# One-hot expansion of a sorted edge list: one comparison of dst mod 128 with both half tables side by side, and a predicated choice

**Trace summary.** How to read it: one execution, slowest core, us unless ns; L and a number is a source line. 1 busy time by engine, 2 the same in 40 slices (tenths; PEclk the granted TensorE clock), 3 DMA queues, 4 the chain that set the end, 5 groups by cost and what they waited for, 6 DMA issues and landing times.

```text
span 8115.0 us, 314263 instructions
## 1 busy us (share of the span) xinstructions
PE 5377.4 (66%) x120519; PEld 4852.0 (60%) x120763; DVE 6996.4 (86%) x9588; ACT 5174.6 (64%) x12507; POOL 3479.2 (43%) x2217
## 2 busy tenths in 40 slices
PE   4410007888699999888899985664665665666664
PEld 3410007888677777777777775554555554655554
DVE  9899934444499999999999998998998888998988
ACT  6720111222288888888888888986666776666775
POOL 5610055777433333333333325553004786005886
PEclk8755558999877777777887775555665555665555
DMA  4000007999733333333333323333994223994223
GB/s 50 18 13 0 20 3 279 332 332 335 251 99 105 105 101 104 105 105 101 103 105 105 102 83 98 87 85 95 295 295 131 80 81 80 293 294 141 82 82 69
DMA packets 510505, 1064.67 MB, mean 131 GB/s; under 512 B 125620, under 2 KB 316404, under 8 KB 493268
## 3 DMA queue, kind: packets, MB, share of 16 engines
q1 hardware_dynamic: 376660, 781.87, 28.3%
q0 software_dynamic: 113856, 281.66, 14.2%
q10 hardware_dynamic: 19904, 0.13, 0.2%
HBM read 777.90 MB, written 285.50 MB: 131 GB/s over the span
## 4 chain that ended last, share of the span: by engine, by line
DVE 38%; issue 23%; PE 12%; DVEq 8%; ACT 7%; DMA 6%; POOL 4%; ACTq 3%; SPq 0%; POOLq 0%
DVE lane_hotb L1599 7%; PE ps L1004 4%; DMA dw_in<-dst_wide 4%; DVEq L1741 4%; PE ps L1110 3%; PE ps L1144 3%; DVE wide_hotb L1800 3%; DVE keys L1337 3%; DVE keys L1338 3%; DVEq L1603 2%; POOL found L581 2%; DVE acc L1608 2%; DVE whole L1692 2%; ACT apartb L856 2%; DVE mirr L1696 2%
## 5 line engine op out<-in xcount | busy, mean ns | idle before, releaser
L1110 PE MATMUL ps<-got,lane_hotb 128*128 128x48 bf16 x28128 | 1278.1, 215 | 866.5 <-DVE lane_hotb L1599 478.3
L1599 DVE TENSOR_TENSOR lane_hotb<-rel_all,iota_b 128x3584 bf16<-128x3584 bf16 x879 | 1774.2, 2019 | 12.8 <-ACT rel_all L869 7.8
L1110 PEld LDWEIGHTS ps<-got,lane_hotb 128*128 128x128 bf16 x28128 | 1169.2, 118 | 975.4 <-issue 496.2
L581 POOL DMA_INDIRECT got<-val_rows,dst_idx x586 | 1135.9, 1938 | 1351.4 <-DMA val_rows<-val_out 1078.7
L581 POOL DMA_INDIRECT xs_buf<-xd_rows,src_idx x488 | 877.0, 1797 | 1812.0 <-DVE mirr L1696 1666.5
L1800 DVE TENSOR_SCALAR wide_hotb<-sw_inb,slot_id 128x2048 bf16<-128x2048 bf16 x976 | 922.9, 1014 | 54.2 <-PE ps L1144 53.8
L1083 PEld LDWEIGHTS ps<-w2c,hid 128*128 128x128 f32 x7808 | 953.8, 199 | 13.6
L1083 PE MATMUL ps<-w2c,hid 128*128 128x32 f32 x7808 | 930.9, 279 | 19.4 <-issue 8.8
L1034 PEld LDWEIGHTS ps<-wide_tab,wide_hot 128*128 128x128 bf16 x23424 | 633.8, 102 | 513.0 <-DVE wide_hot L1593 484.7
L1004 PE MATMUL ps<-row_tab,dst_hot 128*128 128x32 bf16 x31488 | 815.7, 178 | 115.4 <-DVE dst_hot L1552 94.5
L861 ACT ACTIVATE lane_hotb<-apartb,ones 128x512 bf16<-128x512 bf16 x879 | 634.3, 722 | 393.2 <-PE ps L1110 377.8
(11 more groups left out here) (380 smaller groups left out, 10089.6 us busy)
## 6 DMA issues: line engine op xcount, KB each, us to landing
dw_in<-dst_wide SPq DMA_DIRECT2D x128, 1312.0 KB
xd_rows<-xd_out SPq DMA_DIRECT2D x128, 984.0 KB
sw_in<-src_wide SPq DMA_DIRECT2D x244, 512.0 KB, 4.7
sw_inb<-src_wide SPq DMA_DIRECT2D x244, 512.0 KB, 5.3
val_rows<-val_out SPq DMA_DIRECT2D x488, 192.0 KB, 4.2
sw_inb<-src_byte SPq DMA_DIRECT2D x244, 256.0 KB, 4.6
msg_rows<-msg_out SPq DMA_DIRECT2D x244, 200.0 KB, 2.5
got<-val_rows,dst_idx POOLq DMA_INDIRECT x586, 4.4
```

Source lines behind the costliest of these rows:

```text
L581: return pool.indirect_dma_start(out=into, out_offset=None, in_=table, in_offset=bass.IndirectOffsetOnAxis(index, 0))
L1110: last = mm(ps_sum[q][:, half * 3 * D:(half + 1) * 3 * D], lane_hot2[s][:, t, half * P:(half + 1) * P], got[q][:, at:at + 3 * D], start=t ...
L1599: return v.tensor_tensor(to.rearrange("p t (j k) -> p t j k", k=2), rel.unsqueeze(2).to_broadcast(shape), iota_b[:, :].rearrange("p (j k) ...
```

**Timings so far.**

| what | value |
|---|---|
| time, median of 3 runs | 8119.78 us (8115.28 to 8127.05) |
| the profiled execution's own time | 8116.68 us |
| its span | 8115.0 us |
| VectorE (DVE) busy | 6996.4 us, 86% |
| TensorE (PE) busy | 5377.4 us, 66% |
| ScalarE (ACT) busy | 5174.6 us, 64% |
| GpSimd (POOL) busy | 3479.2 us, 43% |
| DMA, mean over the span | 131 GB/s |

**Reference program.**

```python
xs, xd = (x[src], x[dst])          # rows of x for both ends of every edge
F_s = householder(reflection(xs, xd))
F_d = householder(reflection(xd, xs))
L_sd = -jnp.einsum('eki,ekj->eij', F_s, F_d)
...
out = x - zeros.at[src].add(msg_s) - zeros.at[dst].add(msg_d)   # then relu, layernorm, two GCN layers
```

**Modification.** The row's index is now `dst mod 128`, so that one comparison gives one one-hot matrix. Its product with the two half tables side by side (64 columns) puts both candidates into PSUM; ScalarE copies the lower half to SBUF, and VectorE overwrites it with the upper half by a predicated copy where bit 7 of `dst` was set. That bit is taken out beforehand for all rows, turned by TensorE and kept in SBUF as bytes. PSUM is used in units of 16 tiles, four units in turn. The index is stored a second time as bytes; of four rows three are loaded as bf16 and one as bytes, into four buffers; outputs have four buffers too.

```diff
-        dw_in = [sb(f"dw_in{e}", [P, WID], BF16, of=pc) for e in range(2)]
-        dst_hot = [sb(f"dst_hot{e}", [P, 2, WID], BF16, of=pc) for e in range(2)]
-        xd_out = [sb(f"xd_out{e}", [P, COLS, XW], of=pc) for e in range(2)]
+        dw_in = [sb(f"dw_in{k}", [P, WID], U8 if k == 3 else BF16, of=pc) for k in range(4)]
+        dst_hot = [sb(f"dst_hot{e}", [P, WID], BF16, of=pc) for e in range(2)]
+        xd_out = [sb(f"xd_out{k}", [P, COLS, XW], of=pc) for k in range(4)]
+        row_upper = [sb(f"row_upper{k}", [P, COLS], U8, of=pc) for k in range(4)]
...
+        ps_unit = [ps[:, u * 2 * BANK:(u + 1) * 2 * BANK].rearrange("p (t h c) -> p t h c", h=2, c=2 * D) for u in range(4)]
...
+            def load_wide(i, k):
+                rows = dst_byte_v if k == 3 else dst_wide_v
+                sp.dma_start(dw_in[k][:, :], rows[bass.ds((i * 4 + k) * WID, WID)].partition_broadcast(P)).then_inc(wide_got[k], 16)
+
+            def store_row(i, k):
+                sp.wait_ge(row_chosen, i * 4 + (k + 1))
+                sp.dma_start(xd_v[:, bass.ds(i * 4 + k, 1), :],
+                             xd_out[k][:, :, :].rearrange("p t c -> p (t c)").unsqueeze(1)).then_inc(xd_stored[k], 16)
...
+            with sp.Fori(1, P // 4 - 1) as i:
+                for k in range(4):
+                    sp.wait_ge(dhot_ready, i * 4 + (k + 1))
+                    load_wide(i + 1, k)
+                    store_row(i + (-1 if k == 0 else 0), (k - 1) % 4)
...
+            act.wait_ge(sorted_ready, 2)
+            act.activation(dst_perm_8[:, :, :], dst_perm[:, :, :], ACT.Copy).then_inc(bytes_ready, 1)
+            act.wait_ge(halves_done, 2)
+            for b, of in enumerate(ps_upper):
+                n = min(8, COLS - b * 8)
+                last = act.activation(upper[:, b * 8:b * 8 + n, :], of[:, 0:n, :], ACT.Copy)
...
+            def copy_row(i, k, more=True, warm=True):
+                for n, (c, d) in enumerate(UNITS):
+                    if n == 0 and warm:
+                        act.wait_ge(xd_stored[k], i * 16)
+                    if n == 0:
+                        act.activation(row_upper[k][:, :], upper[:, :, bass.ds(i * 4 + k, 1)].rearrange("p t o -> p (t o)"), ACT.Copy)
+                    act.wait_ge(unit_ready, i * 12 + (3 * k + n + 1))
+                    act.activation(xd_out[k][:, c:d, 0:2 * D], ps_unit[(3 * k + n) % 4][:, 0:d - c, 0, :], ACT.Copy).then_inc(unit_copied, 1)
                 if more:
+                    row_table(i, k + 2)
...
+            def expand_row(i, k, warm=True):
+                pe.wait_ge(dhot_ready, i * 4 + (k + 1))
+                pe.wait_ge(rtab_ready, i * 4 + (k + 1))
+                tab = row_tab[k % 2][:, :].rearrange("p (h s c) -> p s h c", h=2, s=3)
+                for n, (c, d) in enumerate(UNITS):
+                    if warm or 3 * k + n >= 4:
+                        pe.wait_ge(unit_chosen, i * 12 + (3 * k + n - 3))
+                    for t in range(c, d):
                         for part in range(3):
-                            at = (half * 3 + part) * 2 * D
-                            last = mm(ps_row[e][:, t, :], dst_hot[e][:, half, t * P:(t + 1) * P], row_tab[e][:, at:at + 2 * D],
-                                      start=half == part == 0, stop=half == 1 and part == 2)
-                last.then_inc(rowx_ready, 1)
+                            last = mm(ps_unit[(3 * k + n) % 4][:, t - c, :, :], dst_hot[k % 2][:, t * P:(t + 1) * P], tab[:, part, :, :],
+                                      start=part == 0, stop=part == 2)
+                    last.then_inc(unit_ready, 1)
...
-            step(v.tensor_scalar(other_i, place_i, 2 * P - 1, None, ALU.bitwise_and))
+            step(v.tensor_scalar(other_i, place_i, P - 1, None, ALU.bitwise_and))
...
+            step(v.tensor_copy(place_i, key[:, :]))
+            step(v.tensor_scalar(place_i, place_i, P, None, ALU.bitwise_and))
+            step(v.tensor_copy(half_perm[:, :, :].rearrange("p j e -> p e j"), place_i.rearrange("p (e j) -> p e j", j=COLS)))
+            dve.sem_inc(halves_done, 1)
...
+            for k in range(4):
+                last = v.memset(xd_out[k][:, :, :], 0.0)
+            last.then_inc(xd_cleared, 1)
+
+            def row_hots(i, k, warm=True):
+                dve.wait_ge(wide_got[k], i * 16 + 16)
                 if warm:
-                    dve.wait_ge(rowx_ready, i * 2 + (e - 1))
-                for half in range(2):
-                    last = v.tensor_scalar(dst_hot[e][:, half, :], dw_in[e][:, :], slot_id[:, half:half + 1], None, ALU.is_equal)
-                last.then_inc(dhot_ready, 1)
+                    dve.wait_ge(unit_ready, i * 12 + (3 * k - 3))
+                v.tensor_scalar(dst_hot[k % 2][:, :], dw_in[k][:, :], slot_id[:, 0:1], None, ALU.is_equal).then_inc(dhot_ready, 1)
+
+            def choose(i, k):
+
+                dve.wait_ge(unit_copied, i * 12 + (3 * k + 3))
+                dve.sem_inc(row_copied_seen, 1)
+                for n, (c, d) in enumerate(UNITS):
+                    last = v.copy_predicated(xd_out[k % 4][:, c:d, 0:2 * D],
+                                             row_upper[k % 4][:, c:d].unsqueeze(2).to_broadcast([P, d - c, 2 * D]),
+                                             ps_unit[(3 * k + n) % 4][:, 0:d - c, 1, :])
+                    last.then_inc(unit_chosen, 1)
+                dve.wait_ge(unit_chosen, i * 12 + (3 * k + 3))
+                dve.sem_inc(row_chosen, 1)
...
+            with dve.Fori(1, P // 4) as i:
+                for k in range(4):
+                    row_hots(i, k)
+                    choose(i, k - 1)
```

More of the change, by code:

```diff
@@ L92, in gnn_kernel @@
         dst_wide = dram("dst_wide", [P, WID], BF16)
+        dst_byte = dram("dst_byte", [P, WID], U8)
         xd_rows = dram("xd_rows", [P * CPR, CH * XW])
@@ L129, in gnn_kernel @@
         alone = sb("alone", [P, LW])
+        upper = sb("upper", [P, COLS, P], U8)
         b2_parts = sb("b2_parts", [P, 3, 2 * D], BF16)
@@ L191, in gnn_kernel @@
         dst_perm = sb("dst_perm", [P, COLS, P], BF16, of=pb)
+        dst_perm_8 = sb("dst_perm_8", [P, COLS, P], U8, of=pb)
+        half_perm = sb("half_perm", [P, COLS, P], BF16, of=pb)
         fore = sb("fore", [P, NW + 1], of=pb)
@@ L322, in gnn_kernel @@
         ps_wide = [ps[:, (2 + l) * BANK:(3 + l) * BANK] for l in range(2)]
-        ps_row = [ps[:, e * 3 * BANK:e * 3 * BANK + COLS * 2 * D].rearrange("p (t c) -> p t c", c=2 * D) for e in range(2)]
+        ps_unit = [ps[:, u * 2 * BANK:(u + 1) * 2 * BANK].rearrange("p (t h c) -> p t h c", h=2, c=2 * D) for u in range(4)]
+        ps_upper = [ps[:, b * BANK:(b + 1) * BANK].bitcast(BF16).rearrange("p (t c) -> p t c", c=P) for b in (0, 1, 2, 3, 6, 7)]
         ps_turn = ps[:, 0:LW * CH // 2].bitcast(BF16).rearrange("p (t c) -> p t c", c=P)
@@ L357, in gnn_kernel @@
         sorted_ready, sorted_stored = sem("sorted_ready"), sem("sorted_stored")
+        bytes_ready = sem("bytes_ready")
         cuts_ready, rear_summed = sem("cuts_ready"), sem("rear_summed")
@@ L368, in gnn_kernel @@
         dhot_ready, rtab_ready = sem("dhot_ready"), sem("rtab_ready")
-        rowx_ready, rowx_copied = sem("rowx_ready"), sem("rowx_copied")
-        xd_stored = [sem(f"xd_stored{e}") for e in range(2)]
-        dw_got = [sem(f"dw_got{e}") for e in range(2)]
+        unit_ready, unit_copied, unit_chosen = sem("unit_ready"), sem("unit_copied"), sem("unit_chosen")
+        row_copied_seen, row_chosen = sem("row_copied_seen"), sem("row_chosen")
+        halves_done = sem("halves_done")
+        xd_stored = [sem(f"xd_stored{k}") for k in range(4)]
         keys_got = sem("keys_got")
@@ L387, in gnn_kernel @@
         acc2_added = [sem(f"acc2_added{l}") for l in range(3)]
-        sw2_got = [sem(f"sw2_got{k}") for k in range(8)]
+        wide_got = [sem(f"wide_got{k}") for k in range(8)]
         whot2_ready = [sem(f"whot2_ready{l}") for l in range(2)]
@@ L411, in later @@
             return not isinstance(i, int) or i * 4 + q >= n
+        UNITS = [(c, min(c + 16, COLS)) for c in range(0, COLS, 16)]
+        assert len(UNITS) == 3
         by_lo = "(h l) c -> l h c"
@@ L417, in gnn_kernel @@
         key_v = key_rows.rearrange(flat).rearrange("(p t) -> p t", p=P)
-        dst_wide_v = dst_wide.rearrange(flat)
+        dst_wide_v, dst_byte_v = dst_wide.rearrange(flat), dst_byte.rearrange(flat)
         src_wide_v = src_wide.rearrange(flat)
@@ L461, in _ @@
             sp.dma_start(dst_wide, dst_perm[:, :, :].rearrange("p j e -> p (j e)")).then_inc(sorted_stored, 16)
+            sp.wait_ge(bytes_ready, 1)
+            sp.dma_start(dst_byte, dst_perm_8[:, :, :].rearrange("p j e -> p (j e)")).then_inc(sorted_stored, 16)
             sp.wait_ge(marks_put, 16 * MARKS)
@@ L466, in _ @@
             sp.dma_start(next_row[0:P - 1, 0:1], dst_list.rearrange("(p c) o -> p (c o)", p=P)[1:P, 0:1]).then_inc(lists_loaded, 16)
-            sp.wait_ge(sorted_stored, 32)
+            sp.wait_ge(sorted_stored, 48)
```

(95 more changed lines are left out.)

**After the run.** Change in run time: -1.4%.

The kernel takes 8009.3 us in the median (7998.2 to 8013.14) against 8123.3 us for the kernel before on the same chip (8115.28 to 8127.05): a ratio of 0.9859, 95% interval 0.9843 to 0.9874, or 114 us less. The profiled execution has a span of 8010.2 us.

The account below looks back on a forecast made before the run. The prediction took DMA engines to bound the row expansion; 73 us from fewer bytes and 20 to 30 from closed DMA gaps, against 10 to 20 us of added costs, gave about 80 us less: 8038 us, range 7975 to 8090.

Parts of the forecast that it names:

- The DMA engines are the limit: In the expansion of the 128 rows, about 930 us, DMA engines bound the time: busy 0.92 to 0.93 at 332 GB/s.
- Neither shortens the stage by itself: In the row expansion, halving TensorE's matmuls and VectorE's dropping one comparison of 1.59 us a row save no stage time alone.
- What counts is bytes: Row loads: one in four halved, 2132 KB a row with the store, 0.57 us less a row, 73 us over 128 rows.
- A further 20 to 30 us: Row loads issued four ahead instead of two close part of the DMA gaps, saving 20 to 30 us more.
- has room: GpSimd, 680.4 us busy with gathers in the row expansion, was taken to have spare time.
- stays near half busy: VectorE in the row expansion loses a 1.59 us comparison, gains predicated copies of about 2 us a row, its load hardly changing.
- should mostly hide: Upper halves and byte copy mostly hide in the wait for marks; with smaller packets and two more clears, 10 to 20 us.
- The rival, TensorE's clock falling as it goes half idle: Row expansion: granted clock falls from 0.91 to half, a row takes 8 us, kernel about 8230 us; slower given 0.06.

**Why the prediction was right, and where its reasons were not.**

The kernel became 1.41% faster, 8009.3 us after 8123.3 us. The main cause is that the loop no longer holds up the loads of the expansion's rows: the DMA engines move 389 GB/s in the stage instead of 332, VectorE's wait for loads fell from 508.6 to 0.2 us, and a row takes 5.65 us instead of 7.15. Of these 1.50 us, 0.36 are the halved load of one row in four (without it a row takes 6.01 us), and 1.14 are the rest of the change. What the total shows of that is capped by GpSimd's gathers of the sorted keys, which now end the stage: the last of them starts 99 us after the last row's store. The forecast of 8038 us, with 7975 to 8090, held the time, but by errors that partly cancel: the rows were out 189 us sooner, about twice the forecast 93 to 103 us (73 for bytes, 20 to 30 for gaps), and the wait for the gathers, which the forecast put at nothing, took 98 us back.

- **"The DMA engines are the limit", at 0.92 to 0.93 busy and 332 GB/s: wrong of the kernel before.** They were slowed by the loop, not the loop by them. The kernel before with nothing but four load buffers moved 375 to 377 GB/s and took 6.28 us a row, then limited by TensorE (198.4 us of 200 busy). A busy share of the DMA engines of 0.93 was not a ceiling on bytes.
- **What slowed the loads** was a ring. SyncE issues loads and stores in one order, and in the kernel before each load stood behind a store, that of the row three before, which waits for that row's matmuls and its copy out of PSUM. So a load wasn't issued as soon as the comparisons had freed its buffer; the account of the kernel before names only the comparisons. From the timeline of the kernel before, and SyncE's waits of 1300 to 1900 us (total us, times, longest):

```profile
1612.06 3.08 DVE L1552 TENSOR_SCALAR dst_hot<-dw_in,slot_id 128x5248 bf16<-128x5248 bf16 x2 [3.23 <-DMA dw_in<-dst_wide]
...
1616.48 1.36 ACT L714 ACTIVATE xd_out<-ps 128x512 f32<-128x512 f32 x3
1618.00 0.35 SPq L477 DMA_DIRECT2D xd_rows<-xd_out  x1
1618.55 0.34 SPq L473 DMA_DIRECT2D dw_in<-dst_wide  x1
...
1626.33 3.08 DVE L1552 TENSOR_SCALAR dst_hot<-dw_in,slot_id 128x5248 bf16<-128x5248 bf16 x2 [4.44 <-DMA dw_in<-dst_wide]
...
SPq L477 <- ACT xd_out L714: 497.0, 84, 8.1
```

  The comparisons free the buffer at 1615.14 us, the load goes out 3.4 us later, behind the store, its row is compared from 1626.33 us on, and that takes 3.1 us: 14.3 us for two rows, or 7.1 a row. All of SyncE's wait is for the copy (497.0 of 600 us), none for the comparisons.
- **"Neither shortens the stage by itself" (fewer matmuls, fewer comparisons): not borne out, though not tested alone.** With loads issued only two rows ahead the changed kernel kept 5.66 us a row and 384 to 388 GB/s, so the deeper queue isn't needed there. But in the changed kernel a load also stands ahead of the store that held it before. With two rows ahead SyncE's wait ahead of the load is now for the comparison:

```profile
SPq L486 <- DVE dst_hot L1593: 348.2, 106, 4.7
SPq L490 <- DVEq L1605: 103.3, 83, 3.0
```

  Shorter work, store order and four output buffers were not taken apart; more load buffers alone broke the ring too (6.28 us).
- **"What counts is bytes", 73 us for the halved load: right for a row, wrong in sign for the total.** Once the ring was broken, the rows followed their bytes (389 GB/s with byte rows, 391 to 393 without), and the byte rows made a row 0.36 us shorter. But with all rows loaded as bf16 the kernel took 7970.5 us, 39 us less (45 by the ratios to the kernel before, 0.9804 and 0.9859, intervals apart): the stage ends with the gathers, and a comparison of bytes, which holds them, takes 2.97 us instead of 1.6.
- **"A further 20 to 30 us" from loads four ahead: mis-sized.** Four load buffers alone, in the kernel before, had the rows out 100 us sooner (last store at 2062.7 instead of 2162.4 us).
- **GpSimd "has room": the step that failed on the other side.** Its 680.4 us of gathers left out the 164.9 us between them: together 845 us of a stage of about 930, with 85.2 us of waiting for rows. Once a row took 5.65 us, the gathers, four to a row, were on their own pace: 117 in 200 us, 1.71 us each, because a gather that meets a comparison of VectorE mostly lasts until just behind it. With half the gathers left out the kernel took 7911.4 us, so about 98 us were lost there. The pace falls with the time in comparisons: 109 in 200 us with two bf16 comparisons a row, 117 with one (bytes in one row of four), 129 with one bf16 comparison; the DMA share was 0.99 to 1.00 in all three, so the load on the DMA engines doesn't explain it.
- **VectorE "stays near half busy": low.** The predicated copies cost 1.8 us a row, as estimated (about 2), but with shorter rows and the byte comparisons its busy share rose from 0.44 to 0.64.
- **The new passes, which "should mostly hide": size right, place wrong.** Together with the clears and smaller packets they stood at 10 to 20 us, and the stage started 15.4 us later. VectorE's own wait for GpSimd's marks (99 indirect DMAs that write entries of two lists) took in its passes, but the cast that turns the upper halves into their order, 11.85 us long, stood beside a mark of 14.50 us where one takes 0.97, and the marks are what the stage waits for.
- **The rival, TensorE's clock falling as it goes half idle: did not happen.** The granted clock in the stage rose from 0.91 to 0.97, and to 1.00 without byte rows, while the matmul's busy share fell from 0.89 to 0.72 and 0.66. In the kernel after, TensorE's waits between 1300 and 1900 us are 2.1 us at most.

The page "SBUF — State Buffer" of the Trainium skill, section "🔬 SBUF: two separate sides", says that VectorE and GpSimd share a pair of ports that one instruction holds as a whole, so that GpSimd can't write the descriptors of its own DMAs while VectorE runs in certain fast modes. The traces agree in what they show: gathers of 0.94 us become 2.25 us beside a bf16 comparison of 1.59 us and 3.58 us beside one of bytes of 2.95 us, and stay at 0.94 us beside predicated copies out of PSUM. Which mode an instruction ran in, no row here shows.

What stays open: behind the stage the kernel after takes 5935.0 us of span and the kernel before 5948.6 us, though nothing there was changed. The other four kernels lie between 5929.5 and 5943.7 us; about 14 us of the 105 between the two profiled spans thus come from a part whose cause was not looked for. Whether the kernel before would have been as fast with its store moved behind the next load, and nothing else, no run shows. The two runs on the depth of the loads were made once each. How long the comparisons hold the gathers was read from traces and from the run without byte rows; a kernel with another form of comparison, or with the upper halves cast elsewhere, was not tried.

**What to carry to other kernels.**

When DMA engines look nearly full, ask first whether a load is issued late, because its buffer isn't free or because it stands behind a store in the queue that issues both: here more buffers alone moved more bytes with the same engines (375 GB/s after 332). An engine that is paced by the loop you make faster becomes the next limit at its own pace, so work out that pace (instructions times the time of one, with the gaps between them and what holds them) before calling it free. And halving the bytes of an operand can cost more in the engine that reads it, and in those that this engine holds up, than the transfer saves.

**What was not expected of the hardware.**

- A GpSimd indirect DMA was held for nearly the whole of some VectorE instructions beside it (comparisons, a cast), not of predicated copies out of PSUM: 3.58 us beside a comparison of 2.95 us, 14.50 us beside a cast of 11.85 us, against 0.94 to 0.97 us alone.
- One-hot comparison of 128x5248: 1.62 us from bf16, 2.97 us from uint8, both written as bf16.
- An int32 to bf16 cast of 128x5248 that also changes the order of its elements took 11.85 us, where the mask operation of the same size ahead of it took 2.89 us.
- The DMA engines at a busy share of 0.92 to 0.93 moved 332 GB/s, at 0.98 to 1.01 in the other kernels 375 to 393 GB/s: the rate rose by more than the share.
